# A reordered opening, and a first large product that goes block by block through two column groups

**Profiler page.** The page is one execution under the profiler, slowest core; times in us unless marked ns, Lnnn a source line. Parts: engine busy times, 40 slices in busy tenths (PEclk is TensorE's granted clock), DMA queues, the critical chain, the costliest instruction groups (busy, mean ns, idle before and its releaser), DMA issues.

```text
span 350.2 us, 7507 instructions
## 1 busy us (share of the span) xinstructions
PE 308.2 (88%) x2870; PEld 233.0 (67%) x2870; DVE 217.0 (62%) x631; ACT 98.5 (28%) x141; POOL 24.5 (7%) x53
## 2 busy tenths in 40 slices
PE   0116681999999999999999999999999999999995
PEld 0013671587877778686969686868777786868663
DVE  6995789657665666567565767476656554534232
ACT  1779830232323232313040312223232020201000
POOL 5220310000200020002000110002000000000000
PEclk9999986799999999999999999999999999999998
DMA  7919701869191938365654748292919292823011
GB/s 270 414 41 247 293 1 58 222 221 342 47 347 61 302 128 291 128 229 205 214 209 157 277 133 290 80 350 65 354 45 314 92 325 96 280 81 122 2 61 60
DMA packets 31485, 65.26 MB, mean 186 GB/s; under 512 B 6506, under 2 KB 7914, under 8 KB 31468
## 3 DMA queue, kind: packets, MB, share of 16 engines
q1 hardware_dynamic: 31468, 65.03, 53.6%
HBM read 55.55 MB, written 8.68 MB: 183 GB/s over the span
## 4 chain that ended last, share of the span: by engine, by line
PE 84%; DVE 13%; issue 1%; DMA 1%; POOL 0%; ACT 0%; DVEq 0%; ACTq 0%
PE lin L536 52%; PE conv L520 25%; PE lin L555 4%; DVE w_lo L613 3%; PE lin L577 1%; PE k_sums L499 1%; DVE x_lo L765 1%; DVE x_top L747 1%; DMA rate<-rates 1%; PE z_turned L547 0%; DVE ex_p L613 0%; DVE kern L717 0%; DVE y L613 0%; DVE sm_n L613 0%; DVE phase L681 0%
## 5 line engine op out<-in xcount | busy, mean ns | idle before, releaser
L536 PE MATMUL lin<-w_hi,y_hi 128*128 128x364 f16 x384 | 122.9, 320 | 0.1
L536 PE MATMUL lin<-w_hi,y_lo 128*128 128x364 f16 x384 | 122.6, 319 | 0.0
L536 PE MATMUL lin<-w_lo,y_hi 128*128 128x364 f16 x384 | 122.6, 319 | 0.0
L520 PE MATMUL conv<-x_hi,toep 128*128 128x256 f16 (+7 forms) x1024 | 102.5, 228 | 4.1 <-DVE y L613 4.1
L520 PE MATMUL conv<-x_lo,toep 128*128 128x256 f16 (+7 forms) x512 | 95.7, 227 | 0.0
L520 PEld LDWEIGHTS conv<-x_hi,toep 128*128 128x128 f16 x1024 | 79.6, 98 | 8.4 <-issue 4.5
L435 ACT ACTIVATE y_hi<-y 128x1024 f16<-128x1024 f32 x16 | 16.9, 1057 | 146.1 <-DVE y L613 146.1
L613 DVE SCALAR_TENSOR_TENSOR y<-conv,y_scale,mask 128x256 f32<-128x256 f32 x64 | 27.8, 479 | 41.0 <-PE conv L520 40.9
L536 PEld LDWEIGHTS lin<-w_hi,y_lo 128*128 128x128 f16 x384 | 37.5, 98 | 22.7 <-issue 0.8
L536 PEld LDWEIGHTS lin<-w_hi,y_hi 128*128 128x128 f16 x384 | 37.5, 98 | 21.1 <-issue 1.2
L536 PEld LDWEIGHTS lin<-w_lo,y_hi 128*128 128x128 f16 x384 | 37.7, 98 | 20.7 <-issue 0.8
(11 more groups left out here) (157 smaller groups left out, 261.9 us busy)
## 6 DMA issues: line engine op xcount, KB each, us to landing
toep<-kernels SPq DMA_DIRECT2D x14, 2048.0 KB, 9.3
xc<-x_cols SPq DMA_DIRECT2D x16, 512.0 KB, 4.2
res<-x_rows SPq DMA_DIRECT2D x16, 512.0 KB, 9.3
out<-res SPq DMA_DIRECT2D x15, 512.0 KB, 3.1
w_raw<-weights SPq DMA_DIRECT2D x4, 1092.0 KB, 8.2
toep<-kernels SPq DMA_DIRECT2D x8, 512.0 KB, 9.5
swapped<-wave SPq DMA_DIRECT2D x12, 64.0 KB, 2.4
res<-lora_b SPq DMA_DIRECT2D x1, 512.0 KB, 12.7
```

Source lines behind the costliest of these rows:

```text
L520: mm = pe.matmul(conv[h // 2][:, h % 2, d:BLOCKS], toep[:, u, part, h, d * P:(d + 1) * P], x[:, u, h, 0:n], start=(d == 0 and part == 0 an ...
L536: mm = pe.matmul(lin[c][:, 0:CH], first[:, u, k], second[:, k, c * CH:(c + 1) * CH], start=(k == 0 and first is y_hi and second is w_hi), ...
```

**Timings so far.**

| | before |
|---|---|
| median of 3 runs | 351.97 us (350.77 to 352.59) |
| profiled execution, its own time | 352.15 us |
| its span in the profile | 350.2 us |
| mean granted TensorE clock | 0.978 of full speed |
| busy: TensorE, VectorE, ScalarE, GpSimd | 88%, 62%, 28%, 7% |
| share of the chain that ended last: TensorE, VectorE | 84%, 13% |

**Task.**

```python
K = 2.0 * einsum('hn,hnl->hl', Cs, exp(dtA[:, :, None] * arange(L))).real   # 64 features, 64 waves, L = 1024
y = irfft(rfft(x * mask, n=2 * L) * rfft(K, n=2 * L))[..., :L]              # x: (32, 64, 1024)
y = (y + x * mask * D[:, None]) * mask
out = y @ W.T + b
scores = y @ gate_w.T + gate_b                                              # ranks 8, 16, 32, 64; top 1
final = sum(sel(y @ A[:r].T @ B[:, :r].T) * routing_weights)                # routing weight of top 1 is 1
return x + out + final
```

**Patch.** On VectorE the first maximum of x (`top_x(0, 0)`) and its scale move from ahead of the first kernels to behind them; the weights' scale comes before the second tile's and before the phases of group 1; two of the lower weight splits come before `weigh_waves(1)`. ScalarE squares all weight blocks in one go, and splits three blocks before x of tile 1. GpSimd starts the ramps of group 1 after the first kernels are split. The swap of halves of group 1's waves, until now two matmuls inside the first convolution, becomes a pair of transfers as in the later groups. TensorE's small products follow the new order. The first large product (t = 0) goes through the blocks k once for column groups 0 and 2 together and then through group 1, with the turn of `z_open` ahead of its last two blocks; until now it took groups 2, 0, 1 one after the other, with the turn behind group 0.

```diff
@@ -323,6 +323,8 @@
                     src = bass.AP(scratch.tensor, (2 * t * HT + h) * KROW + 1, [[1, P], [HT * KROW, 2], [1, LENGTH]])
                     sp.dma_start(toep[:, t, :, h], src).then_inc(early[t][h], 16)
 
+            swap_waves(1)
+
             def step(i, t, u):
                 if known(t + 2, TILES):
                     load_x(t + 2, u)
@@ -390,6 +392,7 @@
                     ins.then_inc(done, 1)
 
             multiply_ramp(0)
+            pool.wait_ge(k_split, 1)
             multiply_ramp(1)
 
             def step(i, t, u):
@@ -452,15 +455,15 @@
                 .then_inc(half_set, 1)
             square_w(0)
             turn_waves(0)
-            square_w(1)
-            square_w(2)
+            for k in range(1, BLOCKS):
+                square_w(k)
             split_x(0, 0)
-            for k in range(3, BLOCKS):
-                square_w(k)
             damp_waves(1)
             turn_waves(1)
+            for k in range(W_EARLY):
+                split_w(k)
             split_x(1, 1)
-            for k in range(BLOCKS):
+            for k in range(W_EARLY, BLOCKS):
                 split_w(k)
             act.wait_ge(b_in, 16)
             act.activation(b_hi[:], b_raw, ACT.Copy).then_inc(b_hi_set, 1)
@@ -510,8 +513,6 @@
                 for h in range(HT):
                     if isinstance(t, int) and t < 2:
                         pe.wait_ge(early[t][h], 32 - 16 * t)
-                    if isinstance(t, int) and t == 0 and h == 2:
-                        swap_waves(1)
                     if h % 2 == 0 and later(t, 1):
                         pe.wait_ge(y_set, 2 * t - 1 + h // 2)
                     for d in range(BLOCKS):
@@ -526,25 +527,38 @@
             def linear(t, u, g=None):
 
                 pe.wait_ge(y_lo_set, t + 1)
-                for n, c in enumerate((2, 0, 1)):
+                def multiply(c, k):
+                    for first, second in ((y_hi, w_hi), (y_hi, w_lo), (y_lo, w_hi)):
+                        mm = pe.matmul(lin[c][:, 0:CH], first[:, u, k], second[:, k, c * CH:(c + 1) * CH],
+                                       start=(k == 0 and first is y_hi and second is w_hi),
+                                       stop=(k == BLOCKS - 1 and first is y_lo), skip_group_check=True)
+                    if k == BLOCKS - 1 and c == 2:
+                        mm.then_inc(z_done, 1)
+
+                def turn_z():
+                    if g is not None:
+                        sum_waves(g)
+                    pe.wait_ge(z_open_set, t + 1)
                     if later(t, 1):
+                        pe.wait_ge(z_lo_set, t)
+                    pe.transpose(z_turned[:, 0:P], z_open[:], ident[:]).then_inc(z_turn_done, 1)
+
+                if isinstance(t, int) and t == 0:
+                    for k in range(BLOCKS):
+                        pe.wait_ge(w_lo_set, k + 1)
+                        for c in (0, 2):
+                            multiply(c, k)
+                    for k in range(BLOCKS):
+                        multiply(1, k)
+                        if k == BLOCKS - 3:
+                            turn_z()
+                else:
+                    for n, c in enumerate((2, 0, 1)):
                         pe.wait_ge(res_set, 3 * t - 2 + n)
-                    for k in range(BLOCKS):
-                        if isinstance(t, int) and t == 0 and c == 2:
-                            pe.wait_ge(w_lo_set, k + 1)
-                        for first, second in ((y_hi, w_hi), (y_hi, w_lo), (y_lo, w_hi)):
-                            mm = pe.matmul(lin[c][:, 0:CH], first[:, u, k], second[:, k, c * CH:(c + 1) * CH],
-                                           start=(k == 0 and first is y_hi and second is w_hi),
-                                           stop=(k == BLOCKS - 1 and first is y_lo))
-                    if c == 2:
-                        mm.then_inc(z_done, 1)
-                    if c == 0:
-                        if g is not None:
-                            sum_waves(g)
-                        pe.wait_ge(z_open_set, t + 1)
-                        if later(t, 1):
-                            pe.wait_ge(z_lo_set, t)
-                        pe.transpose(z_turned[:, 0:P], z_open[:], ident[:]).then_inc(z_turn_done, 1)
+                        for k in range(BLOCKS):
+                            multiply(c, k)
+                        if c == 0:
+                            turn_z()
                 if isinstance(t, int) and t == 0:
                     pe.wait_ge(b_low_set, 2)
                 pe.wait_ge(z_lo_set, t + 1)
@@ -561,17 +575,17 @@
                 pe.matmul(k_reach_sum, ones[:], k_reach[:], start=True, stop=True).then_inc(k_reach_done, 1)
 
             pe.wait_ge(consts_set, 1)
-            sum_tops(0, 0)
             swap_waves(0)
             pe.wait_ge(sizes_set, 1)
             pe.matmul(k_bound_sum, ones[:], k_sizes[:], start=True, stop=True).then_inc(bound_done, 1)
             sum_waves(0)
             sum_reach(0)
+            sum_tops(0, 0)
+            pe.wait_ge(w_square_set, 1)
             pe.wait_ge(x_chain, 1)
+            pe.matmul(w_sum, ones[:], w_square[:], start=True, stop=True).then_inc(w_sum_done, 1)
+            pe.wait_ge(w_scale_set, 1)
             sum_tops(1, 1)
-            pe.wait_ge(w_square_set, 1)
-            pe.wait_ge(x_chain, 4)
-            pe.matmul(w_sum, ones[:], w_square[:], start=True, stop=True).then_inc(w_sum_done, 1)
 
             for _ in range(WARM_UP):
                 pe.matmul(lin[0][:], ones[:], bc(ones[:], 1, [P, 4, P]), start=True, stop=True)
@@ -694,11 +708,11 @@
                 if later(g, 1):
                     dve.wait_ge(k_summed, g)
                 tt(mode_re[:], wave[:, 1], bc(sm["gre"][:, cols], 2, [P, HG, STEP]), ALU.mult).then_inc(mode_chain, 1)
-                if later(g, 2):
-                    dve.wait_ge(swap_in, 32 * g - 32)
+                if later(g, 1):
+                    dve.wait_ge(swap_in, 32 * g)
                     swapped = swapped_sb[:]
                 else:
-                    dve.wait_ge(swap_done, g + 1)
+                    dve.wait_ge(swap_done, 1)
                     swapped = swapped_early
                 tt(mode_im[:], swapped, bc(sm["gim"][:, cols], 2, [P, HG, STEP]), ALU.mult).then_inc(mode_chain, 1)
                 dve.wait_ge(mode_chain, 2 * g + 2)
@@ -771,11 +785,13 @@
                 dve.wait_ge(w_hi_set, k + 1)
                 stt(w_lo[:, k], w_raw[:, k], w_scale[:], w_hi[:, k], ALU.mult, ALU.subtract).then_inc(w_lo_set, 1)
 
-            def scale_w():
-
+            def sum_w():
                 dve.wait_ge(w_squares_set, BLOCKS)
                 with nc.allow_low_precision(reason="a bound, of which the exponent is used"):
                     dve.tensor_reduce(w_square[:], w_squares[:], AX.X, ALU.add).then_inc(w_square_set, 1)
+
+            def scale_w():
+
                 dve.wait_ge(w_sum_done, 1)
                 link(dve.tensor_scalar(w_size[:], w_sum, 2.0**-100, None, ALU.max))
                 settle()
@@ -794,7 +810,6 @@
                 dve.wait_ge(bias_hi_set, 1)
                 tt(b_low[LAST:P], bias_raw[LAST:P], b_low[LAST:P].bitcast(F32), ALU.subtract).then_inc(b_low_set, 1)
 
-            top_x(0, 0)
             wrap_phases(0)
             link(dve.reciprocal(s["rabs2"], s["rabs2"]))
             settle()
@@ -833,7 +848,6 @@
             settle()
             tt(k_sizes[:], s["n1"], s["n2"], ALU.add).then_inc(sizes_set, 1)
             weigh_waves(0)
-            scale_x(0, 0)
             dve.wait_ge(bound_done, 1)
             link(stt(k_bound[:], k_bound_sum, 2.0**-60, s["abs_skip"], ALU.max, ALU.add))
             settle()
@@ -849,10 +863,14 @@
             link(tt(skip_q[:], skip_q[:], k_scale[:], ALU.mult))
             settle()
             take_kernels(0)
+            top_x(0, 0)
+            scale_y(0)
+            scale_x(0, 0)
+            sum_w()
+            top_x(1, 1)
+            scale_w()
+            unscale_y(0)
             split_x(0, 0)
-            top_x(1, 1)
-            scale_y(0)
-            wrap_phases(1)
             scale_x(1, 1)
 
 
@@ -863,13 +881,13 @@
             settle()
             link(dve.tensor_scalar(mask[:], mask[:], 0.5, None, ALU.mult))
             settle()
-            scale_w()
-            unscale_y(0)
+            wrap_phases(1)
             finish_waves(1)
+            for k in range(W_EARLY - 1):
+                split_w(k)
             weigh_waves(1)
             split_x(1, 1)
-            for k in range(W_EARLY):
-                split_w(k)
+            split_w(W_EARLY - 1)
             dve.wait_ge(gate_in, 16)
 
             def take_y(t, u, n):
```

**Effect.** The edit cost 0.79% of the run time.

The changed kernel took 354.28 us (354.13 to 355.03, 4 runs) against 351.74 us of the kernel before in the same runs: a ratio of 1.0079 with a 95% interval of 1.0053 to 1.0105. It is 2.5 us slower. Its profiled execution took 355.03 us, with a span of 353.1 us and a mean granted TensorE clock of 0.971; it was the longest of the four.

A forecast was written before the change was run, and what follows sets the result against it. TensorE limits from about 75 us, so the first large product's start and tail set the end. Removed 6.9 us, added 5.6: start 1.3 earlier; tail loses 0.3; net 1.0. Forecast 351.0 us, range 349.2 to 352.8.

The forecast's parts named there:

- The bound: First large product on TensorE: walking it by blocks waits for nothing less, as x_top stays behind all eight lower weight splits.
- the wait left for the swap: VectorE's wait for the swap transfer queued behind the Toeplitz loads: 1.8 us left, with two weight splits ahead of it.
- strongest way to slower: The swap lands only after the whole backlog, three microseconds later than taken, giving 354.0 us; chance of slower 0.12.
- skip_q: VectorE's opening: its 0.54 us falls, with its neighbour, by 0.5 together, as GpSimd's ramp work no longer runs beside it.
- The new waits for the sine and for the first upper weights: VectorE waits added before the first large product: about 0.8 us for ScalarE's sine, 0.4 for the first upper weights.
- The wait for y_hi: VectorE's wait for ScalarE's y_hi: the old 1.12 us goes, a new 1.4 us comes as ScalarE's list ends later.
- The tail: First large product's tail loses 0.3 us: gate columns done after two thirds, later turn, z's split behind phases and x.

**Why the prediction was wrong.**

The kernel became 2.5 us slower where about 1 us was to be gained. The main cause is the swap of halves of group 1's waves, which the change turned from two matmuls into two transfers issued behind eight Toeplitz loads. They took up to 9.28 us to land, VectorE stood still for 6.61 us, and the first large product started 2.63 us later (62.50 after 59.87). With these transfers issued ahead of the second tile's loads they landed within 2.4 us, the wait was gone, and the kernel took 350.96 us instead of 354.28; with the swap on TensorE again it took 350.28. The other parts of the change together make the kernel faster, by 1.4 us against the 351.70 of the kernel before; put into that kernel alone, the two transfers cost 7.7 us (359.42).

**The bound was right.** The forecast said that the product by blocks would start no earlier, since TensorE's list has a small product on x_top ahead of it and VectorE makes x_top only behind all weight splits. TensorE waited 7.21 us for it after the change (7.16 before). With the former order of column groups put back the product started at 62.45, the same.

**The step that failed is one term of the sum: the wait left for the swap.** It was put at 1.8 us and measured 6.61, 4.8 more. The term leaned on an x tile that "took 8.6 us to land" behind the Toeplitz loads of the kernel before. No tile did: 8.6 is the median of two, one issued at 32.0 us behind these loads, which took 12.8 us, and one issued at 60.9, when no Toeplitz load was under way, which took 4.4. In the view of the x tiles of the kernel before, from 8 to 62 us:

```profile
L253 SPq DMA_DIRECT2D xc<-x_cols x2: 430/585/740, 32.0 to 60.9; - x2
...
DMA to landing us min/median/max: 4.4/8.6/12.8
```

Nor does 1.8 come out of 8.6 by the rows of the runs. In the changed kernel the second transfer was issued at 33.67 and VectorE was ready for it at 36.4, so 8.6 us would have left a wait of 5.9; the 1.8 supposes that it lands at about 38.2. All DMA engines were still busy then, as they had been at that time in the kernel before:

```profile
38.00:40.00 2.00, 2.00 (x34) 1.96 (x32) 2.00 (x3) 2.00 (x3) 0.00 (x0) 1.00 1.06 393
```

The mechanism was foreseen and its price was not. The prediction named a swap that lands only after the whole backlog, 3 us later than in its sum, as its strongest way to slower, at 354.0 us. That this is so near to 354.28 is in part luck: the wait was 4.8 us longer and not 3. The product started 3.9 us later than forecast: 4.8 more for the swap, 0.3 less for y_hi, and some 0.6 less in smaller pieces.

The Trainium skill says under DMA: Bandwidth & Descriptors, in Queues, rings and completion order, that descriptors are consumed in ring order on each DMA engine. The traces fit this: the same two small transfers, issued at the same moments, landed in 2.2 to 2.4 us with half the loads ahead of them and the other half behind, and in up to 9.28 with all of them ahead.

**The smaller terms held.** skip_q, which ran beside GpSimd's ramps in the kernel before, fell from 0.54 to 0.17 us, and the scale of the kernels just ahead of it from 0.45 to 0.17: together 0.65, where 0.5 was forecast. The new waits for the sine and for the first upper weights measured 0.86 and 0.33 us (0.8 and 0.4 were forecast). The wait for y_hi was put at 1.4 us and stayed at 1.12, because the swap delayed VectorE so much that ScalarE was ready; with the swap out of the way it was 3.12 to 3.48 us. By these numbers a wait of 1.8 us for the swap would have hidden in the wait for ScalarE, and the 6.61 us that it was cost only 4.0 us of time: some 2.4 of it would have been spent waiting for ScalarE instead (3.48 less 1.12). With the swap on TensorE again the product started at 58.17, 1.7 us earlier than in the kernel before, where 1.3 was forecast.

**The tail was undersized.** It was put at 0.3 us. In the traces, start of the product to the next convolution went from 14.70 to 15.26 us, with the same 16 or so of its matmuls at the lower clock, and with 0.37 of it an open wait for the split of z: the gate's columns are done after two thirds of the product instead of one third, and VectorE does phases and x before it splits z. With the former order put back it was 14.86 us, with two more matmuls at the lower clock, but the whole time then was 354.59 us, so the runs do not show that the block order costs anything in the end; nor do they show a gain.

**What to carry to other kernels.**

Price a small transfer by when the queue that it joins will be empty, not by its size or by its landing time in a quiet stretch: here the same 64 KB took 2.2 to 2.4 us or up to 9.3, by what had been issued ahead of it. A row that gives a median of two transfers hides which of them is like yours: 8.6 us stood for 12.8 behind the Toeplitz loads and 4.4 away from them. A transfer that the critical engine waits for is issued ahead of loads that are needed later, or its work is left on an engine that comes to it in time. Before a product is reordered so as to take its operands as they come, look at what stands ahead of it on its own engine: here it waited for something else that came last.

**What the runs showed of the hardware.**

Two transfers of 64 KB with 4 MB issued ahead of them, put into the kernel before in place of two matmuls, cost 7.7 us, because they landed after up to 11.2 us.

TensorE's granted clock fell in the gap that the swap opened in the changed kernel: it was 1.00 from 38 to 40 us, 0.55 from 40 to 42 and 0.50 from 42 to 44, after the first convolution had ended with nothing to follow it. The four small kernel sums that came next took 1.22 us at 1.2 GHz, where they had taken 0.69 in the kernel before, which had its convolution right ahead of them at 2.4 GHz (first the changed kernel, then the kernel before):

```profile
43.91 1.22 PE L502 MATMUL k_sums<-wave,mode 128*128 128x128 f32 x4 [6.34 <-DVE mode L719]
...
40.30 0.69 PE L499 MATMUL k_sums<-wave,mode 128*128 128x128 f32 x4
```

The first large product starts at the lower clock in every trace here, and the moment at which the clock rises moves its tail: with the two swap transfers ahead of the second tile's loads some 12 of its 72 matmuls ran at the lower clock and the tail took 14.65 us, with the swap on TensorE 18 and 15.52, from the same start and in the same order. Six matmuls at 0.15 us more each are about that difference. So single traces of this stretch differ by up to 0.9 us whatever the order of the product.

The two cures of the swap differ by 0.7 us in their times (350.28 with the swap on TensorE, 350.96 with the transfers issued earlier), with intervals that overlap, and their profiled executions are the other way round (351.23 and 350.66). That one cure is better is not shown.
